# A decoder layer on one core: cross attention by projected heads in 64x64 blocks instead of folded weight products, with normalisations on ScalarE

### Which function is being tuned?

```python
def _L0_xattn_ref(Q, K, V, WQ, WK, WV, WO, bO):   # HEADS = 16, DK = DV = 64, D_MODEL = 128
    q = (Q @ WQ).reshape(N, ql, HEADS, DK)
    k = (K @ WK).reshape(N, kl, HEADS, DK)
    v = (V @ WV).reshape(N, kl, HEADS, DV)
    compat = jnp.einsum('nqhk,nlhk->nhql', q, k) / math.sqrt(DK)
    weights = jax.nn.softmax(compat, axis=3)
    attn = jnp.einsum('nhqk,nkhv->nqhv', weights, v).reshape(N, ql, HEADS * DV)
    return attn @ WO + bO
...
x = _layernorm(x + attention(x))
x = _layernorm(x + _L0_xattn_ref(x, ctx_1024, ctx_1024, ...))
x = _layernorm(x + experts(x))
```

### What does the change do?

The weights are no longer folded. The setup transposes the loaded query, key and value weights and splits them (`heads_hi`, `heads_lo`). Each tile projects queries from `x1T`, which is now split in two parts as well, and keys and values from the context. Scores and attention go head by head in 64x64 blocks of TensorE, and the output projection is a job of its own (`WO`). The V projection of the self attention goes in two 64-column halves, without the doubled columns. The three normalisations move from VectorE to ScalarE, for which GpSimd also computes `shift`, minus the mean times the reciprocal root. The DMAs of `vb` go. The orders of all engines and the banks are new.

```diff
-                def z_heads(n):
-                    for k in range(2):
-                        last = mm3(ps[BANK[f"Z{n}"]][:, TOK * k:TOK * k + TOK], a_hi[:, 2 * n + k], a_lo[:, 2 * n + k], cT_hi[:], cT_lo[:])
-                def vb_part(n):
...
-                    return mm3(ps[BANK[f"VB{n}"]][:], cT_hi[:, rows], cT_lo[:, rows], vo_hi[:, par, cols], vo_lo[:, par, cols])
+                def heads_of(what, n, hi, lo):
+                    for k in range(2):
+                        cols = slice(P * (2 * n + k), P * (2 * n + k) + P)
+                        last = mm3(ps[BANK["QKV"[what] + f"2_{n}"]][:, TOK * k:TOK * k + TOK], heads_hi[:, what, cols], heads_lo[:, what, cols], hi[:], lo[:])
+                    return last
+                def q2(n):
+                    wait_moved(f"Q2_{n}", i, "X1T")
+                    return heads_of(0, n, x1T_hi, x1T_lo)
+                def k2(n):
+                    return heads_of(1, n, cT_hi, cT_lo)
+                def v2_part(n):
...
+                    return mm3(ps[BANK[f"V2_{n}"]][:], cT_hi[:, rows], cT_lo[:, rows], heads_hi[:, 2, cols], heads_lo[:, 2, cols])
                 def s2(r):
-                            last = mm(ps["S"][64 * h:64 * h + 64, 512 * q:512 * q + 512], x1T[:, T * b:T * b + T],
-                                      z[:, b, 8 * q:8 * q + 8].rearrange("p h t -> p (h t)"))
+                    for c in range(4):
+                        for bpar in range(2):
+                            seq = slice(T * (2 * r + bpar), T * (2 * r + bpar) + T)
+                            for z in range(2):
+                                for e in range(2):
+                                    j, cols = 2 * c + z, 512 * e + P * c + T * bpar
+                                    last = mm(ps["S"][64 * z:64 * z + 64, cols:cols + T], q2T[64 * e:64 * e + 64, j, seq], k2T[64 * e:64 * e + 64, j, seq])
                 def ac(r):
-                            last = mm(ps[BANK["AC1"]][64 * h:64 * h + 64, C * r:C * r + C], p2T[:, r, j, T * h:T * h + T],
-                                      vb[:, 2 * r + h, C * j:C * j + C], j == 0, j == J - 1)
+                    for c in range(J):
+                        for z in range(2):
+                            for bpar in range(2):
+                                h, cols = 4 * (c % 4) + 2 * z + c // 4, 512 * bpar + T * c
+                                last = mm(ps["S"][64 * z:64 * z + 64, cols:cols + T], v2[64 * bpar:64 * bpar + 64, r, DK * h:DK * h + DK],
+                                          p2T[64 * bpar:64 * bpar + 64, r, c, T * z:T * z + T])
+                def wo_turn(r):
+                    wait_moved(f"WO{r}", i, f"AC{r}")
+                    for c in range(J):
+                        last = mm(ps[BANK["WO1"]][:, C * r:C * r + C], oT[:, r, c], wo_sb[:, c], c == 0, c == J - 1)
+                # V of the self attention
-                        last = mm(ps[BANK["V"]][:, C * b:C * b + C], xT[:, b].rearrange("p a t -> p (a t)"), w_attn_sb[:, 2 * C:3 * C])
+                        for par in range(2):
+                            last = mm(ps[BANK["V"]][64 * par:64 * par + 64, T * b:T * b + T], xT[:, b, 0], w_v[:, par])
+                # ScalarE
+                def move_o(r):
+                    for bpar in range(2):
+                        last = copy(oT[:, r, :, T * bpar:T * bpar + T], ps["S"][:, 512 * bpar:512 * bpar + 512].rearrange("p (c t) -> p c t", c=J))
+                def norm(n):
...
+                    act.wait_ge(ln_shift[n - 1], tile + 1)
+                    for r in range(NR):
+                        last = nc.scalar.activation(dst[:, r], rows_of(n, r), ACT.Identity, bias=shift[:, n - 1, r:r + 1], scale=rstd[:, n - 1, r:r + 1])
+                # VectorE
-                def norm(n):
...
-                        last = V.tensor_scalar(dst[:, r], rows_of(n, r), mv[:, n - 1, r, 0:1], rstd[:, n - 1, r:r + 1], ALU.subtract, ALU.mult)
+                def x1T_low():
+                    V.scalar_tensor_tensor(x1T_lo[:], ps[BANK["X1T"]][:, 0:TOK], 1.0, x1T_hi[:].bitcast(F32), ALU.mult, ALU.subtract).then_inc(emptied[BANK["X1T"]], 1)
+                # GpSimd, in root(n)
+                    G.tensor_tensor(minus_mean[:, n - 1], mv[:, n - 1, :, 0], minus[:], ALU.mult).then_inc(ln_eps[n - 1], 1)
+                    G.tensor_tensor(shift[:, n - 1], minus_mean[:, n - 1], rstd[:, n - 1], ALU.mult).then_inc(ln_shift[n - 1], 1)
```

More of the change, by code:

```diff
@@ L81 @@
 SP_ORDER = """
-    x_columns context place1 place0 store x_rows
+    x_columns x_rows context store
 """.split()
 ACT_ORDER = """
-    K queries_hi VB6 Y exp0 VB1 Z7 Z2 relu0 relu1 square0 VB3 exp1 VB2 Z5 VB7 PT0a V PT0b square1 Z1 Z0 relu2 Z6
-    relu3 X1T square2 PT1a PT1b square3 VB5 base3 Z4 VB4 X2T Z3 VB0 logit_exp product_hi0 product_hi1 product_hi2
-    product_hi3 product_hi4 product_hi5 product_hi6 product_hi7
+    Y K exp0 queries_hi V V2_3 V2_0 norm1 V2_1 V2_2 PT0a PT0b x1_hi relu0 exp1 square0 K2_0 K2_3 Q2_3 relu1 K2_2
+    square1 K2_1 base3 PT1b AC0 PT1a relu2 square2 relu3 AC1 square3 Q2_1 norm2 X2T Q2_0 Q2_2 logit_exp norm3
+    heads_hi0 heads_hi1 heads_hi2 heads_hi3 heads_hi4 heads_hi5
 """.split()
 DVE_ORDER = """
[L90 to L94, removed]
+    gate2 row_max0 gate3 less_max0 projected gate4 stats1 gate5 var1 row_sum0 gate6 row_inv0 keys_lo0 queries_lo
+    keys_lo1 gate7 row_max1 gate8 less_max1 x1_lo gate9 allow0 gate10 row_sum1 gate11 row_inv1 gate12 pieces0 gate13
+    p1_0 allow1 gate14 pieces1 gate15 p1_1 weigh0 allow2 weigh1 pieces2 allow3 p1_2 pieces3 attended stats2 var2
+    weigh2 p1_3 weigh3 logits stats3 gate0 var3 gate1 heads_lo0 heads_lo1 heads_lo2 heads_lo3 heads_lo4 heads_lo5
 """.split()
 POOL_ORDER = """
-    context_hi context_lo shares0 shares1 root1 root2 next_x_hi bias_x1 next_x_lo x2_hi x2_lo root3 experts_hi
+    root1 shares0 context_hi context_lo shares1 root2 next_x_hi next_x_lo root3 bias_x1 x2_hi x2_lo experts_hi
     experts_lo
@@ L173, in decoder @@
         router_sb = sb("router_sb", [P, E])
-        a_hi, a_lo = sb("a_hi", [P, H, C], F32R), sb("a_lo", [P, H, C], F32R)
-        vo_hi, vo_lo = sb("vo_hi", [P, 2, J * C], F32R), sb("vo_lo", [P, 2, J * C], F32R)
+        heads_hi, heads_lo = sb("heads_hi", [P, 3, H * DK], F32R), sb("heads_lo", [P, 3, H * DK], F32R)
+        wo_sb = sb("wo_sb", [P, J, C])
         ex_hi, ex_lo = sb("ex_hi", [P, E * C], F32R), sb("ex_lo", [P, E * C], F32R)
@@ L195, in decoder @@
         x1b = sb("x1b", [P, NR, C])
-        x1T = sb("x1T", [P, TOK])
-        z = sb("z", [P, NB, H, T])
+        x1T_hi, x1T_lo = sb("x1T_hi", [P, TOK], F32R), sb("x1T_lo", [P, TOK], F32R)
+        q2T, k2T = sb("q2T", [P, J, TOK]), sb("k2T", [P, J, TOK])
         p2 = sb("p2", [P, NR, H * T])
         p2T = sb("p2T", [P, NR, J, P])
-        vb_raw = sb("vb_raw", [P, NR, 2, J * C])
-        vb = sb("vb", [P, NB, J * C])
+        v2 = sb("v2", [P, NR, H * DK])
+        oT = sb("oT", [P, NR, J, P])
         x2 = sb("x2", [P, NR, C])
@@ L235, in decoder @@
         r1_ready, r2_ready, r3_ready, x1b_ready, sum_steps = (sem(n) for n in ("r1_ready", "r2_ready", "r3_ready", "x1b_ready", "sum_steps"))
-        vb_in = [sem(f"vb_in{r}") for r in range(NR)]
+        x1T_hi_ready, heads_begun = sem("x1T_hi_ready"), sem("heads_begun")
         rowmax_ready, exp_ready, rowsum_ready, rowinv_ready, p2_ready = sem("rowmax_ready"), sem("exp_ready"), sem("rowsum_ready"), sem("rowinv_ready"), sem("p2_ready")
@@ L240, in decoder @@
         base3_ready, out_done = sem("base3_ready"), sem("out_done")
-        ln_stats, ln_var, ln_eps, ln_rstd = ([sem(f"ln{n}_{what}") for n in (1, 2, 3)] for what in ("stats", "var", "eps", "rstd"))
-        N_WEIGHTS = 16 * 8
+        ln_stats, ln_var, ln_eps, ln_rstd, ln_shift = ([sem(f"ln{n}_{what}") for n in (1, 2, 3)] for what in ("stats", "var", "eps", "rstd", "shift"))
+        N_WEIGHTS = 16 * (7 + 4)
         def wait(eng, s, n):
@@ L277, in turns, with heads_part @@
                 body(i)
[L279 to L292, removed]
+        def heads_part(a, n):
+            return a[:, n // 2, 512 * (n % 2):512 * (n % 2) + 512]
         def on(turn):
@@ L302, in at, with rows_of @@
             return ap[bass.ds(t, 1)][0]
+        def rows_of(n, r):
+            if n == 3:
+                return ps[BANK["FF3"]][:, 3 * C:4 * C] if r == 0 else ps[BANK["FF3"]][:, 0:C]
+            return ps[BANK[{1: "PR", 2: "WO1"}[n]]][:, C * r:C * r + C]
         block = ctx.enter_context(nc.Block())
@@ L314, in _ @@
             load(xT, x_t, xT_in, 0)
-            for dst, src in ((wq_ld, wq_t), (wk_ld, wk_t), (wv_ld, wv_t),
-                             (wo_ld.rearrange("p (j c) -> p j c", j=J), wo.rearrange("(j p) c -> p j c", p=P)),
+            wo_rows = wo.rearrange("(k z e p) c -> z e p k c", z=2, e=2, p=DK)
+            for dst, src in ((heads_ld[0], wq_t), (heads_ld[1], wk_t), (heads_ld[2], wv_t),
```

(163 more changed lines are left out.)

46 lines of the change are left out of this document (18 added, 28 removed), and 22 rows, old and new, of the table JOBS.

### What does the profiler show before the change?

One profiled execution on the slowest core, in us unless ns is written; L12 is line 12 of the kernel. 1 busy time (PEld: TensorE's weight loads), 2 busy tenths in 40 slices (PEclk: granted clock), 3 DMA queues, 4 the chain that ended last, 5 costly groups with the idle time before them and its releaser, 6 DMA issues.

```text
span 1191.2 us, 31777 instructions
## 1 busy us (share of the span) xinstructions
PE 1122.3 (94%) x9856; PEld 851.6 (71%) x9856; DVE 1036.7 (87%) x3341; ACT 706.8 (59%) x1418; POOL 364.3 (31%) x489
## 2 busy tenths in 40 slices
PE   3989999999999999999999999999999999999964
PEld 3767777777777777777777777777777777777643
DVE  4669998989899988989998898999898999889667
ACT  3766665566675555676555566655666665556420
POOL 3232233232323233232323323332323232332221
PEclk9999999999999999999999999999999999999978
DMA  4232333332233332233333223333322333321230
GB/s 147 59 79 55 94 94 80 92 79 52 67 92 92 79 92 66 52 80 92 92 79 92 56 52 90 92 83 89 83 52 63 92 92 79 92 72 44 63 76 9
DMA packets 49998, 92.09 MB, mean 77 GB/s; under 512 B 6576, under 2 KB 28592, under 8 KB 49968
## 3 DMA queue, kind: packets, MB, share of 16 engines
q1 hardware_dynamic: 49968, 91.70, 31.6%
HBM read 20.37 MB, written 4.19 MB: 21 GB/s over the span
## 4 chain that ended last, share of the span: by engine, by line
PE 56%; DVE 25%; issue 11%; POOL 3%; ACT 2%; DMA 1%; SPq 1%; DVEq 1%; POOLq 0%; ACTq 0%
PE ps_B L370 45%; DVE sums L776 13%; PE ps_S L370 5%; PE ps_B L487 5%; DVE p L723 3%; DVE x L707 3%; POOL rstd L910 2%; DVE ps_B L776 2%; DVE stats L688 1%; DMA vb<-vb_raw 1%; PE ps_B L457 1%; DVE rowmax L719 1%; SPq L354 1%; DVE mv L694 1%; POOL rstd L908 1%
## 5 line engine op out<-in xcount | busy, mean ns | idle before, releaser
L555 ACT ACTIVATE z<-ps_B 128x512 f32<-128x512 f32 x256 | 149.9, 601 | 212.2 <-PE ps_B L370 208.4
L776 DVE SCALAR_TENSOR_TENSOR sums<-ps_B,gate,sums 128x128 f32<-128x128 f32 x896 | 239.5, 341 | 1.4 <-PE ps_B L370 1.4
L915 POOL TENSOR_TENSOR p<-p,rowinv 128x1024 f32<-128x1024 f32 x64 | 122.0, 1906 | 308.6 <-DVE rowinv L732 308.6
L555 ACT ACTIVATE vb_raw<-ps_B 128x512 f32<-128x512 f32 x256 | 155.4, 607 | 88.6 <-PE ps_B L370 69.3
L370 PE MATMUL ps_B<-cT_hi,a_hi 128*128 128x256 f32 x512 | 157.0, 307 | 0.0
L370 PE MATMUL ps_B<-cT_lo,a_hi 128*128 128x256 f32 x512 | 144.2, 282 | 0.0
L370 PE MATMUL ps_B<-cT_hi,a_lo 128*128 128x256 f32 x512 | 144.1, 281 | 0.0
L370 PE MATMUL ps_S<-z,x1T 128*64 128x512 f32 x512 | 126.3, 614 | 10.1 <-DVE p L723 9.5
L370 PE MATMUL ps_B<-ex_hi,x2T_hi 128*128 128x512 f32 x256 | 114.6, 448 | 18.2 <-DVE sums L776 15.4
L370 PEld LDWEIGHTS ps_B<-cT_hi,a_hi 128*128 128x128 f32 x512 | 96.8, 189 | 44.9 <-issue 25.3
L908 POOL TENSOR_TENSOR rstd<-mv,ln_eps_tile 128x2 f32<-128x2 f32 x96 | 18.9, 197 | 337.2 <-DVE mv L694 336.8
(11 more groups left out here) (106 smaller groups left out, 2466.3 us busy)
## 6 DMA issues: line engine op xcount, KB each, us to landing
vb<-vb_raw SPq DMA_DIRECT2D x256, 256.0 KB, 4.3
xT<-in_x_t SPq DMA_DIRECT2D x32, 256.0 KB, 2.6
cT<-in_ctx_t SPq DMA_DIRECT2D x32, 128.0 KB, 2.3
x_sb<-in_x SPq DMA_DIRECT2D x32, 128.0 KB, 3.5
out<-x SPq DMA_DIRECT2D x32, 128.0 KB, 4.1
staging<-in_wq_t SPq DMA_DIRECT2D x1, 512.0 KB, 4.7
staging<-in_wk_t SPq DMA_DIRECT2D x1, 512.0 KB, 5.8
staging<-in_wv_t SPq DMA_DIRECT2D x1, 512.0 KB, 6.7
```

The lines of the kernel that those rows point to most:

```text
L555: return nc.scalar.activation(dst, src, ACT.Copy, scale=scale)
L776: done = V.scalar_tensor_tensor(after, ps[BANK[f"FF{4 * r + q}"]][:, C * e:C * e + C], gate[:, r, 4 * q + e:4 * q + e + 1], before, ALU.mu ...
L915: G.tensor_tensor(weights, weights, rowinv[:, r].unsqueeze(2).broadcast_to([P, H, T]), ALU.mult).then_inc(p2_ready, 1)
```

### How long did it take before?

| | |
|---|---|
| time, median of 3 runs | 1194.37 us (1193.98 to 1194.49) |
| the profiled execution's own time | 1193.11 us |
| its span on the core | 1191.2 us, 31,777 instructions |
| busy, TensorE matmuls | 1122.3 us (94%), 9,856 of them |
| busy, VectorE | 1036.7 us (87%) |
| busy, ScalarE | 706.8 us (59%) |
| busy, GpSimd | 364.3 us (31%) |
| chain of waits | TensorE 56%, VectorE 25%, issue 11%, GpSimd 3%, ScalarE 2% |

### Did it help?

New time over old: 0.9234, so faster.

The kernel after takes 1102.2 us (median of 4 runs, 1101.76 to 1102.92) against 1194.17 us: the ratio is 0.9234, 95% interval 0.9218 to 0.925, some 92 us or 7.7% less.

The account below looks back on a forecast made before the run. TensorE and VectorE were both taken to bound the kernel; their bounds fall by 85 to 94 us, about half counted: 1194 - 49 = 1145 us, with 1090 to 1220 in 8 of 10 cases.

Parts of the forecast that it names:

- Halving the 85 to 94 us that each bound loses: Whole kernel: TensorE and VectorE meet in one loop with the same eight FF hand-overs, so about half counts, 49 us.
- the two sums: Net savings summed for each engine before halving: TensorE about 85 us less, VectorE 94 us less.
- What either engine sheds can count: Chain of waits runs through TensorE for 56% of the span, VectorE for 25%, so relief of either in its part can count.
- TensorE's busy share overstates its load: Steady stretch: TensorE is recorded busy for 143.83 of 146 us, overstated because overlapping matmuls lengthen each other's records.
- TensorE nets about 85 us less: TensorE's work over the whole kernel: savings less the new blocks and output projection leave about 85 us less.
- 384 fewer matmuls of 512 columns save 87 us: Value projection on TensorE: 12 such matmuls per tile instead of 24, at about 0.226 us each, save 87 us.
- The blocks of 64x64 take 141 us if four run side by side, the output projection 121 us: TensorE: 8,192 block records take 141 us, 1,024 output-projection records 121; 17 us more than the old scores and attention's 245.
- The way to a slower kernel, only two at a time for 282 us: 64x64 blocks on TensorE overlap only two at a time, 282 us instead of 141; near 1250 us; slower given 0.28.
- The V projection in two halves saves 15 us: Paired V projection of the self attention on TensorE: saves some 15 us.
- VectorE loses 94 us: VectorE: normalisations (69.4 us) and 39.5 of waiting for the reciprocal root go, 15 us come: 94 us less.
- ScalarE gains little and has room: ScalarE's load after the change: little added work, with room for it; no size given.
- The longer query path costs some: Path of the queries in the new kernel: longer, costing some time; no size given, a reason for counting about half.

### Why the time fell by 92 us, and where the prediction went wrong

The forecast was 1145 us, faster; it became 1102 us, so the direction held and the gain was nearly twice the forecast.

**The main cause.** In the kernel before two things were nearly equally long, and each hid the other: TensorE's work, which by itself allows 1177 us, and a loop of hand-overs through VectorE's turn, near 1192 us, with the normalisations and their wait for GpSimd's reciprocal root in it. The 1177 us were met twice: with half of the reading of two of VectorE's reductions left out (60 us of its work) the kernel before took 1177.0 us, and with only the third normalisation put behind a later step 1177.1 us, each time with TensorE at 99% of the steady stretch. With half of the value product's matmuls left out, 81 us of TensorE's busy time, it took 1192.1 us, as before. The change shortens both. In the new kernel each part is needed: with the value projection multiplied twice, which gives TensorE 82 us back, it took 1182.4 us, 80 of the 92 us; with the normalisations back on VectorE 1168.6 us, 66 of the 92.

**Loads alone do not explain it.** With both of these loads taken off the old kernel it took 1169.2 us, and with the third normalisation moved as well 1155.9 us, 38 us less than before. The other 54 us came only with the change as a whole. In that last run TensorE was still busy for 21 us more than in the new kernel and VectorE for 6 us less. A turn took 33.80 us, against 32.35 in the new kernel; in the chain of waits TensorE has 24.3 us of the one and 23.9 of the other, and the steps of the other engines 9.5 and 8.5. So 46 of the 54 us lie in the steady turns (32 of 1.45 us), and by this split some 32 of them in steps and waits of the other engines that the new arrangement has off the path; both are estimates from one turn of each trace. Which reordering does it stays open. Waits for the DMAs of the old value path are not it, as none stands in a steady turn of that chain. The new arrangement shows no gain by itself either. With the normalisations back on VectorE the new kernel took 1168.6 us, and the old one 1168.9 with TensorE relieved and the third normalisation moved; with TensorE's 82 us given back the new one took 1182.4, and the old one 1177.0 with VectorE relieved. And a single move can lose. The normalisations moved to ScalarE within the old orders made the kernel 32 us slower, as ScalarE then waited 189 us for GpSimd, against 63 us in the new kernel, and others queued behind it.

Point by point:

- *Halving the 85 to 94 us that each bound loses, because both engines meet in one loop, to 49 us (a little over half).* This is the step that failed. The loop did not keep half: the turn shortened from 35.0 to 32.35 us, and the span by 91 us, as much as the two sums had before they were halved. The reasoning behind the halving does hold for the kernel before, where relieving one engine gave 1 and 15 us, and all the reliefs in the old orders 38. What it left out is the arrangement: the sum has no term for the new orders and banks, and 54 of the 92 us came only with the whole change. So that the measured gain meets the sums before the halving is in part luck, and so is that the direction came true for a change one of whose parts, moved alone, lost 32 us.
- *What either engine sheds can count.* Not for one engine alone: 81 us off TensorE in the old kernel gave nothing, although it was busy for 98.5% of the steady stretch, and 60 us off VectorE gave 15.
- *TensorE's busy share overstates its load, as records lengthen each other.* Not so for the time that at least one record covers: TensorE at 99% of the steady stretch stood at 1177 us, and busy time added to the new kernel came back as time almost one to one.
- *TensorE nets about 85 us less.* Its busy time fell by 95.6 us, from 1122.3 to 1026.7.
- *384 fewer matmuls of 512 columns save 87 us.* The same number put back cost 80 us.
- *The blocks of 64x64 take 141 us if four run side by side, the output projection 121 us.* They are recorded at 75.9 + 74.3 = 150.2 and 122.8 us. Four do run side by side: 64 records of 64 columns in 1.09 us, 17 ns each, where a full-width record of 128 columns takes 112. The way to a slower kernel, only two at a time for 282 us, did not come. The Trainium skill's page "TensorEngine Tiling (Array Packing)", section "Available Configurations", has 64x64 as four independent tiles; the trace agrees, by that 1.09 us.
- *The V projection in two halves saves 15 us.* Its row went from 37.7 to 22.4 us.
- *VectorE loses 94 us.* Its busy time fell by 49.4 us and its idle time by 41.5 us, 91 together; the added low part of the queries' input took 13.4 us where 15 were counted. The wait for the root did not go, it moved: ScalarE waits 62.7 us for GpSimd, and TensorE 20.5 us for the move of `yT` that stands behind it.
- *ScalarE gains little and has room.* It gained 46 us, to 68% of the span. It has room only in an order that fits, as the 32 us lost in the old one show.
- *The longer query path costs some.* No cost of it was seen in the chain of waits; it was not tested alone. Nor was the loss of the 67 MB of DMA traffic, but as a wait it is little of the gain: the old kernel's chain of waits has the DMAs of `vb` only twice, both in the first 131 us, for 11.9 us.

### What carries over to other kernels?

A kernel with fixed orders can have two engines and a loop of hand-overs all at the same length; then relieving any one of them shows little or nothing (1 and 15 us here), and a change that relieves all at once can pay in full. Before discounting a sum because of such a balance, take work off one engine, and then off the other, and see where the time stops: the stops (here 1192 us, 1177 with VectorE relieved, 1169 with TensorE relieved too, and 1156 with one wait moved as well) are the limits in turn. A step moved to an engine with idle time brings its waits with it: everything behind it in that engine's order inherits them.

### What did the runs show of the hardware?

- Going from full-width matmuls into 64x64 blocks costs little. In the timeline of the kernel after, matmuls of 512 columns in one job start 0.23 us apart. From the start of the last one to the first block it is 0.33 us (571.68 to 572.01), so about 0.1 us on the way in; into full-width plain fp32 matmuls it is 0.24 (550.60 to 550.84). On the way out the first matmul stands 0.34 us before the next (573.10 to 573.44), but behind full-width plain ones it is 0.32 as well (551.19 to 551.51), so that 0.1 us is hardly the price of the blocks. The Trainium skill's page "TensorEngine Tiling (Array Packing)", section "Key Properties", says that a change of tiling mode drains TensorE; the trace agrees that something is paid on the way in, about 0.1 us, and does not show whether that is a drain.
- The same normalisation of 128x128 took 456 ns on ScalarE and 403 ns on VectorE, from PSUM on both.
- Halving what a reduction reads from 1,024 to 512 elements per partition took it from 1,218 to 686 ns, so by these two some 150 ns of each do not go with the elements (an estimate: twice 686 less 1,218).
